# Graph attention: a column's weighted sum in two wide matmuls per unit, two units interleaved, and the third unit behind the shared column

## What was changed

A unit's column goes through two matmuls of 390 columns (six heads each) in place of four of 195. A unit's two halves now lie in two of the four groups of 32 partitions, so that the units 0 and 1 fill the groups of one PSUM bank, and the units 2 and 3 those of another. The products of two units alternate column by column, and both units are reported used at the end of the pair. The unit 2 was multiplied ahead of the scores' second part, and is now multiplied with unit 3 behind the shared column. Division, rescaling and the copies to the natural layout follow the new places; the copies of a tile become 8 of 32 x 384 in place of 16 of 32 x 192.

```diff
@@ -1123,11 +1122,15 @@
             def window(c0, n):
                 return ps_s[0:UH, W0 + c0:W0 + c0 + n]
 
-            def acc_of(s, g):
-                return ps_acc[g * UD:(g + 1) * UD, s * 256:s * 256 + GW]
-
-            def by_subtile(width):
-                return ps_acc[:, :].rearrange("p (s x) -> p s x", s=US)[:, :, 0:GW].rearrange("p s (r c) -> p s r c", c=FH)[:, :, :, 0:width]
+            def quarter(s, half):
+                r0 = (s % 2 * 2 + half) * UD
+                return slice(r0, r0 + UD)
+
+            def acc_of(s, half):
+                return ps_acc[quarter(s, half), s // 2 * 512:s // 2 * 512 + GW]
+
+            def by_pair(width):
+                return ps_acc[:, :].rearrange("p (b x) -> p b x", b=2)[:, :, 0:GW].rearrange("p b (r c) -> p b r c", c=FH)[:, :, :, 0:width]
 
             def is_last(j):
                 return isinstance(j, int) and j == NT - 1
...
@@ -1309,10 +1312,9 @@
                         eng.wait_ge(o_made, j + 1)
                         eng.sem_inc(passed, 1)
                         eng.wait_ge(o_fin, j + 1)
-                        for g in range(US):
-                            for s in range(US):
-                                c0 = g // 2 * 512 + g % 2 * GN
-                                last = eng.activation(ps_n[s * UD:(s + 1) * UD, c0:c0 + GN], o[g * UD:(g + 1) * UD, s, :], ACT.Copy)
+                        for s in range(US):
+                            for half in range(2):
+                                last = eng.activation(ps_n[s * UD:(s + 1) * UD, half * 512:half * 512 + GN], o[quarter(s, half), s // 2, :], ACT.Copy)
                         last.then_inc(o_laid, 1)
 
                     def step(j):
...
@@ -1447,40 +1449,35 @@
                             with eng.Else():
                                 rescale(q, j)
 
-                            def unit(b, s):
-                                eng.wait_ge(scaled[s], q + 1)
-                                for c in range(CPU):
-                                    x0 = b * RB + (s * CPU + c) * FROW
-                                    for g in range(US):
-                                        last = eng.matmul(acc_of(s, g), hot_f[:, c, s * UD:(s + 1) * UD], ring[:, x0 + g * GW:x0 + (g + 1) * GW],
-                                                          start=False, stop=True, skip_group_check=True)
-                                last.then_inc(used[s], 1)
+                            def products(b, of, c, at):
+                                x0 = b * RB + at * FROW
+                                for half in range(2):
+                                    last = eng.matmul(acc_of(of, half), hot_f[:, c, of * UD:(of + 1) * UD], ring[:, x0 + half * GW:x0 + (half + 1) * GW],
+                                                      start=False, stop=True, skip_group_check=True)
+                                return last
+
+                            def units(b, some):
+                                for s in some:
+                                    eng.wait_ge(scaled[s], q + 1)
+                                for c in range(CPU - 1):
+                                    for s in some:
+                                        products(b, s, c, s * CPU + c)
+                                for s in some:
+                                    products(b, s, CPU - 1, s * CPU + CPU - 1).then_inc(used[s], 1)
 
                             def first_products(b):
-                                for s in range(min(2, early_of(j))):
-                                    unit(b, s)
-
-                            def next_products(b):
-                                for s in range(2, early_of(j)):
-                                    unit(b, s)
+                                units(b, range(nu // 2))
 
                             def other_products(b):
-                                for s in range(early_of(j), nu - 1):
-                                    unit(b, s)
                                 eng.wait_ge(scaled[US], q + 1)
-                                x0 = b * RB + QX * FROW
                                 for s in range(nu):
-                                    for g in range(US):
-                                        last = eng.matmul(acc_of(s, g), hot_f[:, CPU, s * UD:(s + 1) * UD], ring[:, x0 + g * GW:x0 + (g + 1) * GW],
-                                                          start=False, stop=True, skip_group_check=True)
+                                    last = products(b, s, CPU, QX)
                                 last.then_inc(used[US], 1)
-                                unit(b, nu - 1)
+                                units(b, range(nu // 2, nu))
                             eng.wait_ge(hot_cast, q + 1)
                             eng.sem_inc(passed, 1)
                             by_parity(eng, eng.snap(q % 2), first_products)
                             scores_of_hots(q + 1)
-                            if early_of(j) > 2:
-                                by_parity(eng, eng.snap(q % 2), next_products)
                             scores_of_terms(q + 1)
                             by_parity(eng, eng.snap(q % 2), other_products)
                         tile_quads(eng, j, visit)
```

More of the change, by code:

```diff
@@ L64 @@
 FROW = H * FH + H
-HG = H // US
+HF = H // 2
 FAR = float(1 << 60)
@@ L1039, in gnn_kernel @@
             RB = QC * FROW
-            PR = H // US
-            GW = PR * FH
-            GN = PR * DH
+            GW = HF * FH
+            GN = HF * DH
             ring = sb(st, "ring", [P, 2 * RB])
@@ L1058, in gnn_kernel @@
             lift = sb(st, "lift", [UH, UD])
-            lifts = sb(st, "lifts", [P, US * PR])
+            lifts = sb(st, "lifts", [P, 2 * HF])
             first_of = sb(st, "first_of", [P, US, UH], BF16)
-            head_of = sb(st, "head_of", [UH, US, US, PR])
+            head_of = sb(st, "head_of", [UH, US, 2, HF])
             ident_b = sb(st, "ident_b", [P, P], BF16)
             nil = sb(st, "nil", [P, 2], BF16)
-            rden = sb(st, "rden", [P, US, PR])
-            o = sb(st, "o_g", [P, US, GN])
+            rden = sb(st, "rden", [P, 2, HF])
+            o = sb(st, "o_g", [P, 2, GN])
             turned = sb(st, "turned_g", [P, D])
@@ L1068, in gnn_kernel @@
             wres_b = sb(st, "wres_b", [P, P])
-            ps_acc = pb(st, "ps_acc", US * 256)
+            ps_acc = pb(st, "ps_acc", 1024)
             ps_w = pb(st, "ps_w", 512)
@@ L1196, in _ @@
                     for g in range(US):
-                        last = eng.affine_select(out=head_of[:, g, :, :], in_=head_of[:, g, :, :], compare_op=ALU.not_equal, fill=1.0, base=-g * PR,
-                                                 pattern=[[-H, US], [-1, PR]], channel_multiplier=1)
+                        last = eng.affine_select(out=head_of[:, g, :, :], in_=head_of[:, g, :, :], compare_op=ALU.not_equal, fill=1.0, base=-g * HF,
+                                                 pattern=[[-2 * H, 2], [-1, HF]], channel_multiplier=1)
                     last.then_inc(g_const, 1)
@@ L1394, in rescale @@
                         for g in range(US):
-                            last = eng.matmul(ps_l[g * UD:(g + 1) * UD, 64:64 + US * PR], lift[:, :], head_of[:, g, :, :].rearrange("p s k -> p (s k)"), start=True, stop=True)
+                            last = eng.matmul(ps_l[g * UD:(g + 1) * UD, 64:64 + 2 * HF], lift[:, :], head_of[:, g, :, :].rearrange("p s k -> p (s k)"), start=True, stop=True)
                         last.then_inc(r_all, 1)
@@ L1537, in divide @@
                         eng.wait_ge(used[units_of(j) - 1], q + 2)
-                        eng.tensor_scalar(rden[:, :, :], by_subtile(FH)[:, :, :, DH], 0.5, None, ALU.max).then_inc(o_den, 1)
+                        eng.tensor_scalar(rden[:, :, :], by_pair(FH)[:, :, :, DH], 0.5, None, ALU.max).then_inc(o_den, 1)
                         eng.wait_ge(o_den, j * 2 + 1)
@@ L1543, in divide @@
                             eng.wait_ge(o_laid, j)
-                        eng.tensor_tensor(o[:, :, :].rearrange("p s (r c) -> p s r c", c=DH), by_subtile(DH), rden[:, :, :].unsqueeze(3).to_broadcast([P, US, PR, DH]), ALU.mult).then_inc(o_made, 1)
+                        eng.tensor_tensor(o[:, :, :].rearrange("p b (r c) -> p b r c", c=DH), by_pair(DH), rden[:, :, :].unsqueeze(3).to_broadcast([P, 2, HF, DH]), ALU.mult).then_inc(o_made, 1)
                     def finish(j):
                         eng.wait_ge(o_nat, j + 1)
-                        halves = ps_n[:, :].rearrange("p (g x) -> p g x", g=2)[:, :, 0:2 * GN]
+                        halves = ps_n[:, :].rearrange("p (g x) -> p g x", g=2)[:, :, 0:GN]
                         mine = node(j).rearrange("p (g x) -> p g x", g=2)
@@ L1566, in rescale @@
                         eng.wait_ge(r_all, q + 1)
-                        eng.tensor_scalar(lifts[:, :], ps_l[:, 64:64 + US * PR], 1.0, None, ALU.add).then_inc(r_chain, 1)
```

(13 more changed lines are left out.)

## The computation

```python
def _L1_gnn_ref(h, W_fc, attn_l, attn_r, W_res, src, dst):
    hh = h.reshape(n, H, D)                       # 3125 x 12 x 64
    ft = jnp.einsum('nhd,ed->nhe', hh, W_fc)
    a1 = jnp.einsum('nhd,hd->nh', ft, attn_l)
    a2 = jnp.einsum('nhd,hd->nh', ft, attn_r)
    e = jax.nn.leaky_relu(a1[src] + a2[dst], negative_slope=NEG_SLOPE)
    m = jax.ops.segment_max(e, dst, num_segments=n)
    ee = jnp.exp(e - m[dst])
    denom = jax.ops.segment_sum(ee, dst, num_segments=n)
    alpha = ee / denom[dst]
    agg = jax.ops.segment_sum(alpha[:, :, None] * ft[src], dst, num_segments=n)
    res = jnp.einsum('nhd,ed->nhe', hh, W_res)
    return jax.nn.relu((res + agg).reshape(n, H * D))
...
x = x + _L0_gnn_ref(relu(layernorm(x)), ...)      # two graph convolutions
x = x + _L1_gnn_ref(relu(layernorm(x)), ...)
```

## The kernel as it stood

| what | value |
| --- | --- |
| time without the profiler, median of 3 (lowest to highest) | 1828.44 us (1825.75 to 1831.21) |
| profiled execution, span | 2352.2 us |
| mean granted TensorE clock | 0.823 |
| busy: TensorE matmul, VectorE, ScalarE, GpSimd | 72%, 46%, 32%, 53% |
| instructions in the profiled span | 43432 |

### One profiled run, no edit

The page is one execution under the profiler, slowest core; times in us unless marked ns, Lnnn a source line. Parts: engine busy times, 40 slices in busy tenths (PEclk is TensorE's granted clock), DMA queues, the critical chain, the costliest instruction groups (busy, mean ns, idle before and its releaser), DMA issues. The chain is left out here.

```text
span 2352.2 us, 43432 instructions
## 1 busy us (share of the span) xinstructions
PE 1688.2 (72%) x13383; PEld 970.3 (41%) x13384; DVE 1093.6 (46%) x1947; ACT 760.0 (32%) x2383; POOL 1241.2 (53%) x1297
## 2 busy tenths in 40 slices
PE   6367788787888577877877858882676676667765
PEld 4134444444444334444443434451344444444444
DVE  7423334333334143444443434341666666666667
ACT  6400011100111011111111111121566666666766
POOL 2356566565664455555554545415555555556551
PEclk9968788988888878788878878786777877887878
DMA  7778878777786677777777767637688888888883
GB/s 217 276 258 288 291 259 270 265 268 265 262 270 206 207 255 262 247 261 256 250 259 256 231 231 242 234 105 268 214 267 268 267 272 268 268 265 267 268 267 104
DMA packets 139994, 585.27 MB, mean 249 GB/s; under 512 B 30615, under 2 KB 32751, under 8 KB 139945
## 3 DMA queue, kind: packets, MB, share of 16 engines
q0 software_dynamic: 100272, 497.49, 64.2%
q1 hardware_dynamic: 32563, 67.72, 8.7%
q10 hardware_dynamic: 7110, 19.43, 2.2%
HBM read 534.42 MB, written 50.12 MB: 249 GB/s over the span
## 5 line engine op out<-in xcount | busy, mean ns | idle before, releaser
L708 POOL DMA_INDIRECT ring_c<-table,slot_c x834 | 803.0, 963 | 657.4 <-issue 225.4
L1204 POOL DMA_INDIRECT ring<-table,slot x417 | 412.9, 990 | 296.7 <-issue 101.7
L1455 PE MATMUL ps_acc<-ring,hot_f 128*32 128x195 f32 x3136 | 270.4, 385 | 193.2 <-issue 145.9
L958 DVE TENSOR_TENSOR hots<-iota,units 128x256 f32<-128x256 bf16 x102 | 43.1, 424 | 534.5 <-remote 139.8
L1349 ACT ACTIVATE ring<-ring,weight x1152 | 279.0, 335 | 0.6
L1455 PEld LDWEIGHTS ps_acc<-ring,hot_f 128*32 128x32 f32 x3136 | 142.6, 124 | 317.1 <-issue 232.7
L1621 DVE TENSOR_TENSOR ring<-ring,ps_w 128x3120 f32 x72 | 242.6, 3397 | 15.4 <-issue 10.2
L901 PE MATMUL ps_yb<-weights,sum_tb 128*128 128x512 f32 (+1 forms) x576 | 218.5, 540 | 27.8 <-issue 26.5
L901 PE MATMUL ps_ya<-weights,sum_ta 128*128 128x512 f32 (+1 forms) x576 | 196.0, 497 | 0.0
L906 PE MATMUL ps_sum0a<-ring_c,hots 128*32 128x192 f32 x1600 | 134.1, 360 | 72.7 <-issue 63.0
L906 PE MATMUL ps_sum1a<-ring_c,hots 128*32 128x192 f32 x1536 | 135.1, 363 | 69.0 <-issue 68.8
(11 more groups left out here) (296 smaller groups left out, 2083.7 us busy)
## 6 DMA issues: line engine op xcount, KB each, us to landing
ring_c<-table,slot_c POOLq DMA_INDIRECT x834
table<-weights SPq DMA_DIRECT2D x25, 396.0 KB
table<-nodes SPq DMA_DIRECT2D x25, 384.0 KB
table<-nodes ACTq DMA_DIRECT2D x25, 384.0 KB
turned_table<-weights SPq DMA_DIRECT2D x25, 384.0 KB
nodes<-in_x ACTq DMA_DIRECT2D x24, 384.0 KB
turned_g<-turned_table SPq DMA_DIRECT2D x24, 384.0 KB
out_x<-nodes SPq DMA_DIRECT2D x24, 384.0 KB
```

What stands on the lines that cost most here:

```text
L708: eng.indirect_dma_start(out=ring[:, t * QH + k, :], out_offset=None, in_=table, in_offset=bass.IndirectOffsetOnAxis(ap=slot[t][:, k:k + 1 ...
L958: eng.tensor_tensor(hots[k][:, :, :].rearrange("p (s c) d -> p s c d", c=CPU), iota0[:, :].unsqueeze(1).unsqueeze(2).to_broadcast([P, 2, C ...
L1204: eng.indirect_dma_start(out=ring[:, b * RB + at * FROW:b * RB + (at + 1) * FROW], out_offset=None, in_=table3, in_offset=bass.IndirectOff ...
L1455: last = eng.matmul(acc_of(s, g), hot_f[:, c, s * UD:(s + 1) * UD], ring[:, x0 + g * GW:x0 + (g + 1) * GW], start=False, stop=True, skip_g ...
```

## Expected

The prediction took TensorE's gapped products, 4.3 us a visit behind the VectorE chain, as the bound. Of at most 108 us it expected about 14 us back, from 1828 to 1814 us, range 1765 to 1845 us.

## Timing with the edit

New time over old: 1.0338, so slower.

The changed kernel takes 1890.54 us (median of 4, 1885.73 to 1893.45) against 1829.33 us for the kernel before in the same comparison (median of 4, 1825.75 to 1831.21). The ratio is 1.0338, with a 95% interval of 1.0317 to 1.0359: 61.2 us slower. The forecast was 1814 us, in a range of 1765 to 1845 us.

A forecast was written before the change was run, and what follows sets the result against it.

The forecast's parts named there:

- the gaps: Pauses called "issue" before TensorE's attention matmuls, 145.9 of 193.2 idle us; halving the records would save about 14 us.
- the later release of the ring slots: In the attention stage, unit 0 is free one unit later and unit 2 only at the end; counted against the saving.
- its rival: Attention stage: late gathers land after VectorE wants the next quad's terms; 1 us a visit, 1853 us; slower given 0.28.
- the chain through VectorE: Attention visit: score differences ready at 1872.1, TensorE 4.3 us behind; this chain does not shorten and limits the saving.
- a possible 108 us: Attention stage: most that fewer matmuls could save, 25 x 4.3 us, if gaps count instructions and exist without the profiler.
- the nine requests behind unit 2: Attention stage: unit 2 is free only at the end, so nine of seventeen gathers are asked for after the last pair.

## Looking back

### Why the prediction was wrong

The main cause of the 61.2 us is that TensorE reports the ring slots of units 0 and 1 later. GpSimd, which asks for the gathered rows, has almost no idle time to give away in this stage. Two runs show it. With all products left as they were, and only the reports of units 0 and 1 put behind parts of unit 2's products, the kernel took 1875.83 us against 1828.04. With the old narrow matmuls and only the pair of units 0 and 1, it took 1890.33 us against 1831.62. The changed kernel took 1890.54 against 1829.33.

**The step that failed.** The sum behind 1814 us was 1828 less 14 us for the gaps, so it put the later release of the ring slots at nothing; only its rival had it, at 1 us a visit. Moving the reports alone cost 47.8 us, about 2.0 us in each of 24 visits, the changed kernel's visits grew by 2.6 us, and the 14 us did not come.

**What bounds the stage: wrong.** The prediction took the chain through VectorE and the gaps in TensorE's products as the bound, from a profile in which a visit took 29 us. In a second profile of the unchanged kernel a visit takes 22.1 us on average. A request takes 0.95 us of GpSimd and the next starts 0.30 us later, so the 17 requests of a visit take 17 x 1.25 = 21.3 us. GpSimd's request stream nearly filled the visit, and the landings behind it already held VectorE up by 30.4 us in 21 visits. The DMA engines had little room either: they were busy for 0.94 of the 500 us that hold these visits. Requests took the same 0.95 us in the first profile, where that share was 0.82 in this stage, so their length does not come from full DMA engines. The Trainium skill, page "DMA: Bandwidth & Descriptors", section "Anatomy of one DMA — SWDGE (gpsimd) path", calls the generation of descriptors small and variable within a transfer's fixed cost. For these gathers of 128 rows the traces show 0.95 us of the engine each, and that decides.

**The gaps as something to win back: the suspicion was right, the sum was not.** The forecast gave 14 us of a possible 108 us to fewer matmuls, and said that most of the gaps belong to the profiler. The second profile bears that out: it has a span of 1829.8 us where the first had 2352.2, and a unit's 32 records take 1.53 us in one run. With wide matmuls in the old order the kernel took 1845.65 us against 1831.62, a cost of 14.0 us and not a gain of 14. There a unit alone fills two of the four partition groups, and took 2.81 us instead of 1.53. In the changed order, where two units fill all four, narrow matmuls took 1885.01 us against 1831.62, so the wide ones show no gain there either.

**The later release: right mechanism, wrong size, and the weaker half stressed.** The prediction put late gathers as its strongest way to a slower time, with 1 us of waiting a visit and 1853 us. The time from the first request to the last, 416 steps on, rose from 541.1 to 604.8 us, which is 2.6 us a visit, and VectorE's wait for landings rose from 30.4 / 21 = 1.4 us to 89.3 / 20 = 4.5 us a visit. The starts of the requests and of VectorE's copies of the score terms, as means over the middle of the stage, show how. With a ring of two quads the loop spans two visits. From a quad's first request to VectorE's copy of its terms took 26.0 us before and 26.7 after, of which the last request to the copy took 5.3 us in both. From that copy to the first request two quads later, for the same half of the ring, took 17.9 us before and 22.9 after, as the pair must end in between. Together that is 43.9 and 49.6 us, or 22.0 and 24.8 us a visit.

The Trainium skill, page "Perfetto Trace Analysis", section "DMA Instruction — SWDGE (GPSIMD)", says that such a request's slice ends with its last descriptor, and not with the data. The traces agree: slices of 0.95 us, landing 3.7 to 6.6 us after the issue.

The prediction also stressed the nine requests behind unit 2. The late place of unit 2 alone cost 16.1 us (1847.72 against 1831.62), and the pair of units 0 and 1 alone cost 58.7 us. In the changed kernel GpSimd idled 54.6 us before the first slots of unit 0 and 17.6 us before those of unit 2.

**What the pair adds.** In the old order unit 0 is multiplied while VectorE scales unit 1, and in the visit read it is reported 2.2 us before GpSimd gets to it. The pair starts only when both are scaled, and runs slowly: in the changed kernel it took 4.3 us at a mean granted clock of 0.65, where two single units took 1.5 us each at 1.00.

**What stays open.** The kernel with only the reports moved is 10.9 us short of the one with only the pair, 47.8 against 58.7 us. Slower products, the lower clock that came with them, and later scores are candidates in the pair, and no run parts them. Nor does a run say whether the DMA engines would bound the stage if GpSimd's requests were cheaper. Nor was it tried whether the wide form gains with a ring that holds more than two quads.

### What to carry to other kernels

When a ring of buffers is refilled by an engine with little idle time, the order of the consumer's work sets when requests can start. Batching two units for a fuller array delays the first report by a whole unit, so add up the requester's time per round (here 17 x 1.25 us of 22.1) before moving a report. And compare the profiled span with the unprofiled time first. Where they differ as here, 2352.2 against 1828.44 us, take no bound from its waits, and profile again.

### What the runs showed of the hardware that was not expected

The same program left profiles with spans of 2352.2 and 1829.8 us. In the first, single attention matmuls stood up to 2.3 us apart with "issue" as the only reason. In the second TensorE's attention products idled 46.4 us, 41.6 of them for VectorE, so those gaps were all but gone, while GpSimd's 417 requests cost the same (411.6 us busy against 412.9).

TensorE's granted clock in the stretches of the first products; columns are the busy times by engine, then PEclk, DMA share and GB/s. The first fence is the changed kernel's pair, the second the kernel before in its second profile, unit 1 of a visit and units 0 and 1 of the next:

```profile
core 0: us, PE busy (x) PEld busy (x) DVE busy (x) ACT busy (x) POOL busy (x), PEclk, DMA share, GB/s
1500.90:1505.20 4.30, 4.29 (x33) 1.45 (x34) 3.17 (x1) 4.30 (x19) 3.31 (x4) 0.65 0.97 311
1528.20:1532.50 4.30, 4.26 (x33) 1.46 (x33) 3.21 (x1) 4.30 (x19) 2.78 (x3) 0.65 0.90 309
```

```profile
1504.90:1506.40 1.50, 1.48 (x33) 0.97 (x33) 1.50 (x1) 1.50 (x8) 1.20 (x2) 1.00 0.93 338
1523.10:1524.60 1.50, 1.50 (x32) 0.93 (x32) 1.50 (x2) 1.50 (x8) 0.95 (x2) 1.00 1.03 389
1526.50:1528.00 1.50, 1.48 (x33) 0.97 (x33) 1.50 (x1) 1.50 (x8) 1.20 (x2) 1.00 0.99 397
```

TensorE had been idle for 3.54 and 4.79 us before these products of the two pairs. A mean of 0.65 is a mix of the two levels, 1.2 and 2.4 GHz, and the pair took 4.3 us where two units at 1.00 took 3.0 us in sum. TensorE had also been idle 1.67 to 1.90 us before units at 1.00, so these rows show only that the longer idle times went with the lower clock.
